# Decoder layer on eight cores: input chunks in tensors of their own in HBM

## The chip, the cores and the metric

The kernel runs on all 8 cores of one Trainium2 chip, with one program and no traffic between the cores. The metric is the device time of one execution, in microseconds, of the slowest core. Each core has its own copy of the inputs in HBM. Cores 0 to 3 are one die, 4 to 7 the other.

## What is computed

One decoder layer on x of 4 batches x 512 tokens x 512 features, in float32, cut to what matters:

```python
x = layernorm(x + softmax(causal(q @ k.T / sqrt(32))) @ v @ w_o)   # 16 heads; q, k, v = x @ w_qkv
q2, k2 = ctx @ Wq.T + bq, ctx @ Wk.T + bk                         # ctx: 512 tokens x 256
x = layernorm(x + x @ softmax(q2 @ k2.T).T)
g, u = act_quant(x) @ ternary(w_gate).T, act_quant(x) @ ternary(w_up).T   # 512 -> 2048
x = layernorm(x + act_quant(hadamard(silu(g) * u)) @ ternary(w_down).T)   # 2048 -> 512
```

`act_quant` rounds each token to 8 bits; `ternary` scales a weight by the mean of its absolute values and rounds it to -1, 0 or 1.

## The kernel before

Two cores share a batch: each computes k and v of all 512 tokens and the rest for its own 256, as two slots of 128 rows. The order of the work is written out by hand in `layer_steps()`, one list of steps which all engines walk in the same order, each doing its part of a step. SyncE has a list of its own (L364 to L407): it issues every DMA of the kernel, on one queue.

**The first stage** projects q, k and v. The contraction over 512 features goes in four chunks of 128 (`KD = 4`). For each chunk c three transfers come in: the chunk of x (`x_raw[:, c, :]`, 128 partitions x 2 KB, L367), the v columns of the weight chunk (128 x 2 KB, L368), and its q and k columns (128 x 4 KB, L369). Each chunk is split into a rounded high part (ScalarE, L437, L441, L445) and the remainder (VectorE, L559; GpSimd at L416 for v of chunks 1 to 3), and TensorE multiplies the parts in three terms (L776 to L778): v of four row tiles, k and q of the first head group. Then the other weights of the first stage: `wx_raw`, `ctx_raw`, the two biases and the masks; ScalarE waits for the first four of these together at L448. After the projections the scores of the first head group begin (`ms`, L842): they mark the end of the first stage below.

**The later loads.** The four quarters of the gate weight (1 MB each, 128 x 8 KB) follow at once; those of the up weight when the first-stage weights have been read; `wo_raw`, `x_own` and `hadamards` after the last q and k; the four quarters of the down weight, two and two, when the gate weight and the up weight have been made ternary and their space is free (L402). ScalarE sums the absolute values of each quarter (`abs`, L461), VectorE makes it ternary (`tern`, L657 and L658), at the places that the list gives.

**Where the inputs lie.** On the host `chunks(a)` brings a matrix of n x m to [128, n/128, m]: the row of one partition holds all its chunks one behind the other. So a transfer of one chunk reads 128 rows with a pitch in HBM: 8 KB for x, 24 KB for w_qkv, 32 KB for gate, up and down, and 5.5 KB for `consts`, in which identity, Hadamard matrices and masks lie side by side. `w_o`, `wx`, `ctx_T` and `x_own` are each read whole, with no gap between their rows. In SBUF each chunk has the same place in both kernels.

Of the kernel before, what the change touches and what calls it, by code (L numbers as in the profile page):

```python
# [16 lines left out]
P = 128  # L17
B, T, D = 4, 512, 512
# [33 lines left out]
IDENT, H128, H16, MASKS = 0, P, 2 * P, 3 * P  # L52
# [3 lines left out]
def hadamard(n):  # L56
    h = np.ones((1, 1), np.float32)
    while h.shape[0] < n:
        h = np.block([[h, h], [h, -h]]).astype(np.float32)
    return h  # L60


def constants(half):

    c = np.zeros((P, NCONST), np.float32)
    row, col = np.arange(P)[:, None], np.arange(P)[None, :]
    c[:, IDENT:IDENT + P] = np.eye(P)
    c[:, H128:H128 + P] = hadamard(P)
    c[:, H16:H16 + P] = np.kron(hadamard(FT), np.eye(P // FT))
    masks = c[:, MASKS:].reshape(P, 4, 2, P)  # L70
    for s in range(SLOTS):
        masks[:, s, 0] = np.where(col > row, NEG, 0.0)
        masks[:, 2 + s, 0] = np.where(col < row, NEG, 0.0)
        masks[:, s, 1] = masks[:, 2 + s, 1] = 0.0 if PAIR_SEEN[half][s] else NEG
    return c
# [147 lines left out]
def decoder_layer(nc, io):  # L223
    mem = Memory(nc)
    steps = layer_steps()
    names = [n for n, _, part, parts in steps if part == parts - 1]
    bank_of = {n: b for n, b, _, _ in steps if b is not None}
    banks = [Order(n for n in names if bank_of.get(n) == k) for k in range(8)]
    halves = Order(n for n in names if n[0] in SPLIT)
# [5 lines left out]
    raw = [[gate_raw[:, q, :] for q in range(4)], [up_raw[:, q, :] for q in range(4)],  # L235
           [down_raw[q // 2][:, q % 2, :] for q in range(4)]]
# [7 lines left out]
    x_raw = mem.at("x_raw", mem.EXPS, [P, KD, T], F32)  # L244
    w_raw = mem.at("w_raw", mem.FFN_B, [P, KD, 3 * D], F32)
# [13 lines left out]
    masks_raw = mem.at("masks_raw", mem.FFN_B + 28, [P, 8 * P], F32)  # L259
# [9 lines left out]
    hadamards = mem.at("hadamards", mem.W_QKV + 40, [P, 2 * P], F32)  # L269
# [19 lines left out]
    ident = mem.small("ident", [P, P], F32)  # L289
# [8 lines left out]
    masks = mem.small("masks", [P, 4, 2 * P], BF16)  # L298
# [23 lines left out]
    consts_loaded, masks_loaded, ctx_loaded, own_loaded, wo_loaded = \  # L322
        (sem(f"{n}_loaded") for n in ("consts", "masks", "ctx", "own", "wo"))
    x_loaded = [sem(f"x_loaded{c}") for c in range(KD)]
    wv_loaded, w_loaded = ([sem(f"{n}_loaded{c}") for c in range(KD)] for n in ("wv", "w"))
    ffn_loaded = [[sem(f"{n}_loaded{q}") for q in range(4)] for n in ("gate", "up", "down")]
    hadamards_loaded = sem("hadamards_loaded")
# [17 lines left out]
    def wait_full(eng, name):  # L345

        eng.wait_ge(full[bank_of[name]], banks[bank_of[name]].after(name))
# [6 lines left out]
    def wait_ternary(eng, k, which):  # L354

        eng.wait_ge(ternary_ready, max(terns.after((k, q)) for q in which))
# [5 lines left out]
    with psum, nc.Block() as block:  # L362

        @block.sync  # L364
        def _(sp):
            for c in range(KD):
                sp.dma_start(x_raw[:, c, :], io["x_T"][:, c, :]).then_inc(x_loaded[c], 16)  # L367
                sp.dma_start(w_raw[:, c, 2 * D:], io["w_qkv"][:, c, 2 * D:]).then_inc(wv_loaded[c], 16)  # L368
                sp.dma_start(w_raw[:, c, 0:2 * D], io["w_qkv"][:, c, 0:2 * D]).then_inc(w_loaded[c], 16)  # L369
            sp.dma_start(ident[:], io["consts"][:, IDENT:IDENT + P]).then_inc(consts_loaded, 16)  # L370
            sp.dma_start(wx_raw[:], io["wx"]).then_inc(ctx_loaded, 16)
            sp.dma_start(ctx_raw[:], io["ctx_T"]).then_inc(ctx_loaded, 16)
            sp.dma_start(bias[:, 0:1], io["bq"]).then_inc(ctx_loaded, 16)
            sp.dma_start(bias[:, 1:2], io["bk"]).then_inc(ctx_loaded, 16)
            sp.dma_start(masks_raw[:], io["consts"][:, MASKS:]).then_inc(masks_loaded, 16)

            def load_weights(k, *which):
                for q in which:
                    sp.dma_start(raw[k][q], io[("gate", "up")[k]][:, q, :]).then_inc(ffn_loaded[k][q], 16)

            load_weights(0, 0, 1, 2, 3)

            sp.wait_ge(v_first_ready, 1)
            sp.wait_ge(v_split_ready, KD - 1)
            sp.wait_ge(split_ready, 2 * KD)
            load_weights(1, 0, 1, 2)

            sp.wait_ge(consts_ready, N_CONSTS)
            wait_full(sp, ("xproj", 0))
            wait_full(sp, ("xproj", 1))  # L390
            load_weights(1, 3)

            wait_full(sp, ("k", NG - 1))
            wait_full(sp, ("q", NG - 1))
            sp.dma_start(wo_raw[:], io["w_o"]).then_inc(wo_loaded, 16)
            sp.dma_start(x_own[:], io["x_own"]).then_inc(own_loaded, 16)
            sp.dma_start(hadamards[:], io["consts"][:, H128:MASKS]).then_inc(hadamards_loaded, 16)
            for k in range(2):

                wait_ternary(sp, k, range(4))  # L400
                for q in (2 * k, 2 * k + 1):
                    sp.dma_start(raw[2][q], io["down"][:, q, :]).then_inc(ffn_loaded[2][q], 16)  # L402
            for s in range(SLOTS):
                sp.wait_ge(out_ready, s + 1)
                sp.dma_start(io["out"][s * P:(s + 1) * P, :], out_sb[:, s, :]).then_inc(out_stored, 16)
            sp.wait_ge(out_stored, 16 * SLOTS)
# [538 lines left out]
                    ins.then_inc(full[bank], 1)  # L945


def chunks(a):

    n, m = a.shape  # L950
    return np.ascontiguousarray(a.reshape(n // P, P, m).transpose(1, 0, 2))
# [45 lines left out]
```

## Time and profile before

| | us |
|---|---|
| median of 3 runs | 194.0 (192.21 to 197.95) |
| the profiled execution, its own time | 193.55 |
| its span from the first to the last instruction, slowest core (4) | 191.8 |
| spans of the 8 cores | 184.4 to 191.8 |
| TensorE busy on core 4 | 148.7 (78%) |
| VectorE busy | 113.3 (59%) |
| ScalarE busy | 101.2 (53%) |
| the one DMA queue of the kernel, share of 16 engines | 33.2% |

The profile is that of the slowest core. The time of the execution is 1.75 us more than its span (193.55 - 191.8); nearly all of that lies outside the instructions. In the rows below a line of a timeline gives start, duration, engine, line, operation, and in brackets how long the engine had been idle and what released it; xN is the number of instructions merged. SPq is SyncE's queue, and its duration is that of the issuing instruction, not of the transfer.

### The profile page before, as it was taken

Reading aid. Unit: us, or ns where it says so; the run is one execution under the profiler, and the core shown is the slowest. Engines: PE = TensorE matmul, PEld = TensorE weight load, DVE = VectorE, ACT = ScalarE, POOL = GpSimd, SP = SyncE. Lnnn points to the kernel's source line nnn. Section 1 sums busy time; section 2 is a strip of 40 time slices with the busy share of each in tenths; the row PEclk is TensorE's granted clock in tenths of the full one; section 3 lists DMA queues with packets and bytes.
Section 4 is the critical chain, followed back from the end, with each engine's and each line's share of the span. In section 5 each row is a group of like instructions: output and inputs, shape, how many; then the busy total and the mean of one; then the engine's idle time right before and its main releaser. Section 6 shows DMA issues by size and latency. Waiting matters only on the chain.

```text
span 191.8 us, 3325 instructions; the slowest of 8 cores (184.4 to 191.8 us)
## 1 busy us (share of the span) xinstructions
PE 148.7 (78%) x1254; PEld 119.7 (62%) x1254; DVE 113.3 (59%) x234; ACT 101.2 (53%) x201; POOL 7.4 (4%) x17
## 2 busy tenths in 40 slices
PE   7594979959879676659958097394998999968980
PEld 7473858848558555347555065334878999958770
DVE  0243626172694356396824606997458788897972
ACT  2426337347475859387755944083584536765330
POOL 0003120000000000000000002000010000000011
PEclk9998899988979999787987979879799999996999
DMA  4999889998300720000000091002920000000002
GB/s 108 164 205 363 263 286 317 337 354 362 157 5 0 270 91 0 3 0 0 0 3 0 19 374 46 3 0 65 273 103 2 3 0 3 0 0 3 0 0 109
DMA packets 5054, 20.58 MB, mean 107 GB/s; under 512 B 816, under 2 KB 1072, under 8 KB 3376
## 3 DMA queue, kind: packets, MB, share of 16 engines
q1 hardware_dynamic: 5040, 20.38, 33.2%
q8 instruction: 10, 0.16, 0.3%
q14 instruction: 4, 0.03, 0.1%
HBM read 19.86 MB, written 0.52 MB: 106 GB/s over the span
## 4 chain that ended last, share of the span: by engine, by line
PE 44%; DVE 23%; ACT 12%; DMA 7%; issue 7%; SPq 6%; POOLq 0%; POOL 0%; ACTq 0%; DVEq 0%
DMA w_raw<-w_qkv 7%; PE bank L910 6%; DVE rounded L657 5%; PE bank L891 4%; PE bank L942 4%; PE bank L776 4%; PE bank L777 4%; PE bank L778 3%; ACT exps L485 3%; PE bank L865 3%; PE bank L842 3%; ACT absolute L461 3%; PE bank L927 2%; PE bank L855 2%; PE bank L917 2%
## 5 line engine op out<-in xcount | busy, mean ns | idle before, releaser
L485 ACT ACTIVATE exps<-bank,neg_max 128x256 f32<-128x256 f32 (+1 forms) x32 | 18.1, 578 | 11.4 <-DVE neg_max L616 8.8
L616 DVE TENSOR_REDUCE neg_max<-bank 128x1 f32<-128x256 f32 (+1 forms) x32 | 15.6, 550 | 11.7 <-PE bank L845 11.7
L865 PE MATMUL bank<-probsT,v_sb 128*32 128x128 f32 x192 | 7.8, 300 | 13.6 <-ACT probsT L502 9.3
L855 PE MATMUL bank<-ident,exps 128*128 128x128 f32 x96 | 14.3, 294 | 4.0 <-ACT e_sb L476 2.1
L865 PEld LDWEIGHTS bank<-probsT,v_sb 128*32 128x32 f32 x192 | 5.6, 119 | 15.7 <-issue 13.4
L855 PEld LDWEIGHTS bank<-ident,exps 128*128 128x128 f32 x96 | 11.6, 150 | 5.8 <-ACT probsT L502 2.5
L776 PE MATMUL bank<-xT_lo,wqkv_hi 128*128 128x512 f32 (+1 forms) x32 | 12.2, 382 | 1.2 <-DVE wqkv_lo L559 1.2
L777 PE MATMUL bank<-xT_hi,wqkv_lo 128*128 128x512 f32 (+1 forms) x32 | 11.9, 371 | 0.0
L776 PE MATMUL bank<-wqkv_lo,xT_hi 128*128 128x512 f32 x16 | 8.0, 502 | 4.7 <-POOL wqkv_lo L416 2.5
L778 PE MATMUL bank<-xT_hi,wqkv_hi 128*128 128x512 f32 (+1 forms) x32 | 11.5, 359 | 0.0
L559 DVE TENSOR_TENSOR wqkv_lo<-w_raw,wqkv_hi 128x1024 fp32r<-128x1024 f32 (+1 forms) x5 | 5.6, 1117 | 9.8 <-ACT wqkv_hi L445 9.3
L502 ACT COPY probsT<-bank 128x512 f32<-128x512 f32 x16 | 8.8, 601 | 3.6 <-PE bank L855 3.6
L927 PE MATMUL bank<-hadamards,y1T 128*128 128x128 f32 x64 | 9.5, 303 | 0.4 <-ACT y1T L536 0.4
L461 ACT ACTIVATE absolute<-down_raw 128x2048 bf16<-128x2048 f32 x4 | 7.6, 1907 | 3.1 <-DMA down_raw<-down 3.1
L910 PE MATMUL bank<-x2qT,gate_t 128*128 128x128 bf16 x128 | 9.3, 233 | 0.0
L910 PE MATMUL bank<-x2qT,up_t 128*128 128x128 bf16 x128 | 9.2, 229 | 0.0
L526 ACT ACTIVATE gated<-scaled 128x512 f32<-128x512 f32 x8 | 5.0, 627 | 7.8 <-DVE scaled L713 7.8
L927 PEld LDWEIGHTS bank<-hadamards,y1T 128*128 128x128 f32 x64 | 8.5, 210 | 0.7 <-ACT y L540 0.6
L910 PEld LDWEIGHTS bank<-x2qT,up_t 128*128 128x128 bf16 x128 | 8.5, 104 | 0.6 <-issue 0.6
L917 PE MATMUL bank<-hadamards,inner 128*128 128x128 f32 x64 | 8.7, 279 | 0.0
L910 PEld LDWEIGHTS bank<-x2qT,gate_t 128*128 128x128 bf16 x128 | 8.6, 106 | 0.1
L776 PEld LDWEIGHTS bank<-xT_lo,wqkv_hi 128*128 128x128 f32 x32 | 6.9, 214 | 2.8 <-DVE wqkv_lo L559 1.6
(152 smaller groups left out, 346.8 us busy)
## 6 DMA issues: line engine op xcount, KB each, us to landing
gate_raw<-gate SPq DMA_DIRECT2D x4, 1024.0 KB, 20.3
up_raw<-up SPq DMA_DIRECT2D x4, 1024.0 KB, 19.1
down_raw<-down SPq DMA_DIRECT2D x4, 1024.0 KB, 7.7
w_raw<-w_qkv SPq DMA_DIRECT2D x4, 512.0 KB, 11.5
x_raw<-x_T SPq DMA_DIRECT2D x4, 256.0 KB, 10.6
w_raw<-w_qkv SPq DMA_DIRECT2D x4, 256.0 KB, 11.9
wo_raw<-w_o SPq DMA_DIRECT2D x1, 1024.0 KB, 6.0
ctx_raw<-ctx_T SPq DMA_DIRECT2D x1, 512.0 KB, 7.9
```

Source lines behind the costliest of these rows:

```text
L461: act.activation(absolute[min(k, 1)][:], raw[k][q], ACT.Abs, accum_out=abs_sum[:, k, q:q + 1]).then_inc(summed, 1)
L485: act.activation(exps[s][:, j, :], src[:, 0:Q if s == 0 else T], ACT.Exp, bias=neg_max[:, g, s, j:j + 1], accum_out=sums_of[:, g, s, j:j + ...
L616: dve.tensor_reduce(neg_max[:, g, s, j:j + 1], src[:, 0:Q if s == 0 else T], AX_X, ALU.max, negate=True).then_inc(max_ready, 1)
L657: link(dve.tensor_scalar(steps_of[:], raw[k][q], w_scale[:, k:k + 1], 1.0, ALU.mult, ALU.min))
L776: pe.matmul(out, lhs[0], rhs[1], start=start, stop=False)
L777: pe.matmul(out, lhs[1], rhs[0], start=False, stop=False)
L778: return pe.matmul(out, lhs[0], rhs[0], start=False, stop=stop)
L855: ins = pe.transpose(out[:, at:at + P], exps[s][:, j, pos * P:(pos + 1) * P], ident[:])
L865: pe.matmul(out[DH * j:DH * (j + 1), 0:P], v_sb[:, pos, head * DH:(head + 1) * DH], probsT[s][:, j, pos * P:(pos + 1) * P], start=pos == 0 ...
L910: ins = pe.matmul(out[:, j * P:(j + 1) * P], weight[:, c, (4 * n + j) * P:(4 * n + j + 1) * P], x2qT[:, s, c * P:(c + 1) * P], start=c == ...
L917: ins = pe.matmul(out[:, j * P:(j + 1) * P], inner[:, n, j * P:(j + 1) * P], h128, start=True, stop=True)
L927: ins = pe.matmul(out[:, j * P:(j + 1) * P], y1T[:, n % 2, j * P:(j + 1) * P], h16, start=True, stop=True)
```

## The change

Every chunk that one DMA reads becomes a tensor, or an outermost slice of one, with no gap between its rows. `w_qkv` is cut into `w_v` ([4, 128, 512]) and `w_qk` ([4, 128, 1024]); `x_T`, `gate`, `up` and `down` get the chunk as their first axis; `consts` is cut into `ident`, `hadamards` and `masks`. The order of the DMAs, what they write, their sizes, the semaphores, and all work of the other engines stay as they are. `parts` runs on the host ahead of the kernel.

```diff
@@ the sync engine's list @@
             for c in range(KD):
-                sp.dma_start(x_raw[:, c, :], io["x_T"][:, c, :]).then_inc(x_loaded[c], 16)
-                sp.dma_start(w_raw[:, c, 2 * D:], io["w_qkv"][:, c, 2 * D:]).then_inc(wv_loaded[c], 16)
-                sp.dma_start(w_raw[:, c, 0:2 * D], io["w_qkv"][:, c, 0:2 * D]).then_inc(w_loaded[c], 16)
-            sp.dma_start(ident[:], io["consts"][:, IDENT:IDENT + P]).then_inc(consts_loaded, 16)
+                sp.dma_start(x_raw[:, c, :], io["x_T"][c]).then_inc(x_loaded[c], 16)
+                sp.dma_start(w_raw[:, c, 2 * D:], io["w_v"][c]).then_inc(wv_loaded[c], 16)
+                sp.dma_start(w_raw[:, c, 0:2 * D], io["w_qk"][c]).then_inc(w_loaded[c], 16)
+            sp.dma_start(ident[:], io["ident"]).then_inc(consts_loaded, 16)
...
-            sp.dma_start(masks_raw[:], io["consts"][:, MASKS:]).then_inc(masks_loaded, 16)
+            sp.dma_start(masks_raw[:], io["masks"]).then_inc(masks_loaded, 16)
...
-                    sp.dma_start(raw[k][q], io[("gate", "up")[k]][:, q, :]).then_inc(ffn_loaded[k][q], 16)
+                    sp.dma_start(raw[k][q], io[("gate", "up")[k]][q]).then_inc(ffn_loaded[k][q], 16)
...
-            sp.dma_start(hadamards[:], io["consts"][:, H128:MASKS]).then_inc(hadamards_loaded, 16)
+            sp.dma_start(hadamards[:], io["hadamards"]).then_inc(hadamards_loaded, 16)
...
-                    sp.dma_start(raw[2][q], io["down"][:, q, :]).then_inc(ffn_loaded[2][q], 16)
+                    sp.dma_start(raw[2][q], io["down"][q]).then_inc(ffn_loaded[2][q], 16)
@@ the host's layout @@
+def parts(a):
+
+    return np.ascontiguousarray(a.transpose(1, 0, 2))
...
-        "w_qkv": chunks(np.asarray(L0_attn_w_qkv)),
+        "w_v": parts(w_qkv[:, :, 2 * D:]),
+        "w_qk": parts(w_qkv[:, :, 0:2 * D]),
...
-        "gate": chunks(np.asarray(L0_ffn_w_gate).T),
-        "up": chunks(np.asarray(L0_ffn_w_up).T),
-        "down": chunks(down).reshape(P, 4, 2048),
+        "gate": parts(chunks(np.asarray(L0_ffn_w_gate).T)),
+        "up": parts(chunks(np.asarray(L0_ffn_w_up).T)),
+        "down": parts(chunks(down).reshape(P, 4, 2048)),
...
-            "x_T": chunks(tiles.reshape(T, D).T),
+            "x_T": parts(chunks(tiles.reshape(T, D).T)),
...
-            "consts": constants(half),
+            "ident": np.ascontiguousarray(consts[:, IDENT:IDENT + P]),
+            "hadamards": np.ascontiguousarray(consts[:, H128:MASKS]),
+            "masks": np.ascontiguousarray(consts[:, MASKS:]),
```

## Rows read from the trace of the kernel before

**Rows 1.** Spans of the cores: the fastest and the slowest.

```profile
core 0: 184.4 us, clock 0.943
core 4: 191.8 us, clock 0.910
```

**Rows 2.** The page's DMA rows, core 4, in 40 slices of 4.8 us.

```profile
DMA  4999889998300720000000091002920000000002
GB/s 108 164 205 363 263 286 317 337 354 362 157 5 0 270 91 0 3 0 0 0 3 0 19 374 46 3 0 65 273 103 2 3 0 3 0 0 3 0 0 109
DMA packets 5054, 20.58 MB, mean 107 GB/s; under 512 B 816, under 2 KB 1072, under 8 KB 3376
```

**Rows 3.** Chain of waits, core 4: start, duration, what.

```profile
12.41 13.04 DMA w_raw<-w_qkv
25.48 1.06 ACT wqkv_hi L445
26.57 1.24 DVE wqkv_lo L559
```

**Rows 4.** Timeline of SyncE's queue, core 4.

```profile
1.17 0.42 SPq L368 DMA_DIRECT2D w_raw<-w_qkv  x1
...
3.89 2.57 SPq L367 DMA_DIRECT2D x_raw<-x_T  x1
...
61.07 0.33 SPq L395 DMA_DIRECT2D wo_raw<-w_o  x1
```

**Rows 5.** Timeline of ScalarE, core 4.

```profile
25.48 1.05 ACT L445 CAST wqkv_hi<-w_raw 128x1024 fp32r<-128x1024 f32 x1 [0.69 <-DMA w_raw<-w_qkv]
29.88 0.62 ACT L448 CAST wx_hi<-wx_raw 128x512 fp32r<-128x512 f32 x1 [3.35 <-DMA bias<-bk]
```

**Rows 6.** Timeline of TensorE, core 4: matmuls after a wait, and the first scores.

```profile
7.91 0.77 PE L776 MATMUL bank<-wqkv_lo,xT_hi 128*128 128x512 f32 x1 [2.22 <-DVE wqkv_lo L559]
...
17.26 0.58 PE L776 MATMUL bank<-wqkv_lo,xT_hi 128*128 128x512 f32 x1 [2.47 <-POOL wqkv_lo L416]
...
27.85 0.50 PE L776 MATMUL bank<-xT_lo,wqkv_hi 128*128 128x512 f32 x1 [1.19 <-DVE wqkv_lo L559]
...
40.74 0.39 PE L842 MATMUL bank<-qk_lo,qk_hi 32*128 32x256 f32 x4 [1.94 <-issue]
```

**Rows 7.** Timelines of core 0: first matmul, last chunk's cast, first scores.

```profile
10.44 0.76 PE L776 MATMUL bank<-wqkv_lo,xT_hi 128*128 128x512 f32 x1 [4.74 <-DVE wqkv_lo L559]
...
19.95 1.05 ACT L445 CAST wqkv_hi<-w_raw 128x1024 fp32r<-128x1024 f32 x1 [0.65 <-DMA w_raw<-w_qkv]
...
35.98 0.39 PE L842 MATMUL bank<-qk_lo,qk_hi 32*128 32x256 f32 x4 [1.94 <-issue]
```

**Rows 8.** Stretches of core 0: busy time by engine, granted clock, DMA share, GB/s.

```profile
4.00:8.00 4.00, 1.69 (x8) 1.40 (x7) 0.69 (x1) 0.62 (x1) 0.00 (x0) 1.00 0.89 112
8.00:12.00 4.00, 1.56 (x4) 1.30 (x5) 1.40 (x2) 2.40 (x4) 0.00 (x0) 1.00 0.98 362
```

**Rows 9.** Stretches of core 4, the same columns.

```profile
8.00:12.00 4.00, 4.00 (x10) 3.17 (x11) 1.23 (x1) 1.05 (x1) 0.00 (x0) 1.00 0.98 157
12.00:16.00 4.00, 2.79 (x10) 2.08 (x8) 0.69 (x1) 1.24 (x2) 0.15 (x1) 1.00 0.94 272
...
28.00:40.00 12.00, 10.80 (x54) 8.88 (x54) 5.25 (x8) 6.40 (x12) 0.00 (x0) 1.00 1.00 334
64.00:68.00 4.00, 2.24 (x24) 1.57 (x24) 0.92 (x5) 4.00 (x11) 0.00 (x0) 1.00 0.98 373
113.00:115.00 2.00, 2.00 (x6) 0.82 (x5) 0.18 (x1) 1.66 (x2) 0.00 (x0) 0.99 1.01 426
```

**Rows 10.** Timeline of ScalarE, core 4, at the down weight.

```profile
138.23 1.91 ACT L461 ACTIVATE absolute<-down_raw 128x2048 bf16<-128x2048 f32 x1 [2.24 <-DMA down_raw<-down]
```

**Rows 11.** The down weight's tile, core 4: duration ns, first and last start us.

```profile
L461 ACT ACTIVATE absolute<-down_raw x4: 1894/1910/1913, 126.5 to 141.6; 128x2048 bf16<-128x2048 f32 x4
...
L657 DVE TENSOR_SCALAR rounded<-down_raw,w_scale x4: 1276/1277/1286, 155.8 to 166.6; 128x2048 int16<-128x2048 f32 x4
```

**Rows 12.** The page's DMA issues: count, KB each, median us to landing.

```profile
gate_raw<-gate SPq DMA_DIRECT2D x4, 1024.0 KB, 20.3
```

More of the change, by code:

```diff
@@ L962 @@
     down = np.asarray(L0_ffn_w_down).T.reshape(FT, FT, P // FT, D).transpose(1, 0, 2, 3).reshape(FF, D)
+    w_qkv = chunks(np.asarray(L0_attn_w_qkv))
     same = {
-        "w_qkv": chunks(np.asarray(L0_attn_w_qkv)),
+        "w_v": parts(w_qkv[:, :, 2 * D:]),
+        "w_qk": parts(w_qkv[:, :, 0:2 * D]),
         "w_o": chunks(np.asarray(L0_attn_w_o)),
@@ L975 @@
         b, half = divmod(core, SHARE)
+        consts = constants(half)
         tiles = x[b].reshape(TT, P, D)[list(TILE_ORDER[half])]
```

## The prediction

> **What bounds the kernel now.** I read the spans of the cores first, because the program is the same on all eight and only the data differ: they end 7.4 us apart [rows 1]. Then the page's two DMA rows: the engines are busy from the start to about 48 us, but in the first two slices they move 108 and 164 GB/s where later slices of the same phase have 337 to 362 [rows 2]. So the start is where transfers are slow. The chain of waits on the slowest core says whether that matters: it runs through the transfer of the weight chunk for 13.04 us, then into the cast, the remainder and the matmul of the last chunk [rows 3]. After that no DMA of length stands in it. The first stage is bound by the landing of x and w_qkv, and the rest by the hand-written order of engine work.
>
> What a late landing costs is read from two cores. On core 4 the last q and k columns are cast at 25.48 and the scores begin at 40.74 [rows 5, 6]; on core 0 these are 19.95 and 35.98 [rows 7]. The difference of the landings is 5.5 us and that of the scores 4.8 us, and the cores end 7.4 us apart [rows 1]: from the first scores to the end core 0 needs 184.4 - 35.98 = 148.4 and core 4 needs 191.8 - 40.74 = 151.1. A microsecond gained at the last chunk is therefore worth about one at the end, less where TensorE becomes the bound, and core to core the tail scatters by 2 to 3 us.
>
> Core 4's first stage holds three waits of TensorE for data: 2.22 before the first matmul, 2.47 and 1.19 later [rows 6]. At 27.85 it goes on without a break to the scores, so what lands after the last weight chunk (the small weights, for whose biases ScalarE waits until 29.88 [rows 5]) is hidden under about 10 us of matmuls.
>
> **The change part by part.** What does not change: a transfer writes 128 rows in SBUF of 2, 4 or 8 KB each. The packets say how they are made: there are 35 transfers of 128 rows, 4480, and 16 more for each, 560, which with the 14 packets of instructions make the 5054 of the page [rows 2]. One row is one packet, also for `w_o`, which is read whole. So the number and sizes of the packets stay the same, and only the addresses from which they are read move. SyncE's issuing instructions may get shorter: 0.42 for a chunk with a pitch, 0.33 for the whole `w_o` [rows 4]. That is at most 0.09 x 3 = 0.3 us on the first chunk; from the seventh on SyncE is held up for 2.57 by the transfers ahead [rows 4], so there it is worth nothing. I put it at 0, with 0.3 of gain as the other bound.
>
> The first stage reads 4 x (256 + 256 + 512) KB = 4.19 MB of x and w_qkv. On core 4 it has landed by 25.48, so over 24.7 us from the first issue it came at 170 GB/s. This is the one term that can move the time. Two bounds for it:
> - Upper bound of the gain: the rate that both cores of each pair keep up later, 334 GB/s while gate and up load [rows 9]. Then 4.19 MB need 12.5 us, and the last chunk is in by 15. TensorE becomes the bound: core 0 has no wait for data after its first matmul and needs 35.98 - 10.44 = 25.5 us from there to the scores [rows 7]. From core 4's own first matmul at 7.91 [rows 6] that gives scores at 33.4, which is 7.3 us earlier, and a time of 193.55 - 7.3 = 186.2.
> - The other bound: the pitch of the rows has nothing to do with the slow start, and the gain is 0, or the new addresses are worse (a rival below).
>
> Which of these is nearer? Two readings say the second. First, a pitch can be compared with none in one row size. `w_o`, `x_own` and `hadamards`, of which the first two are read whole, move at 373 GB/s; the first pair of the down weight, with rows of 8 KB at a pitch of 32 KB, moves at 426 [rows 9]. The pitch costs nothing there. Second, core against core: from 8 to 12 us core 0 moves 362 GB/s [rows 8], core 4 157 [rows 9]. Both are then in chunks 0 to 2 of the same tensors with the same pitches and row sizes. And core 0 itself moved 112 GB/s in the 4 us before [rows 8], with its DMA engines 89% busy. The same layout is slow and fast within one core, in a time of 4 us, so what is slow is a time and not a layout: the slow stretch ends on core 0 at about 8 us, and on core 4 at about 12, from where it moves 272 GB/s with still the same transfers [rows 9]. I take a gain of 0 for this term, and keep 7.3.
>
> What the trace shows of long pitches is the row of the down weight just named. The Trainium skill speaks to the same point (DMA: Bandwidth & Descriptors, "Latency and other measured facts"): it reports that copies lose rate when the rows' pitch is a large power of two, about half at 4 MiB, while 512 KiB still ran at nearly the full rate. With the pitches of 8 to 32 KB here that rule would give no gain, and the time would be that of my sum; its advice to lay tiles out contiguously would, taken alone, promise one.
>
> **The other transfers.** Gate and up land some 20 us after their issue (gate: [rows 12]), because they queue behind each other; their first reader that could wait, the sums of absolute values, is never held up by them, since no transfer of theirs stands in the chain of waits. The gain is 0. For the down weight ScalarE does wait, 2.24 before its third quarter [rows 10], but its last sum, which starts at 141.6 and takes 1.9, ends at 143.5, and the ternary steps that use them start only at 155.8 [rows 11]; that cover is 12 us. If it were gone a quarter would cost at most those 2.24. `w_o`, `x_own` and `hadamards` are issued from 61.07 [rows 4], beside work that does not need them, and no wait for them stands in the chain. The three cuts of `consts` are read by work that follows the last chunk. All 0.
>
> **The sum.** Profiled time 193.55 (span 191.8 and 1.75 around it); first stage -0 (bounds -7.3 and the rival's +5); issuing -0; later loads -0. This gives 193.5, within the spread of the runs and 0.5 below their median of 194.0. About 2% of the time, 3.9 us, is what a measurement of this kernel can tell from no change.
>
> **The rivals.**
> A, the pitch is what makes the start slow. At the start the sixteen engines go through the same transfers in step, and with a pitch of 8 or 24 KB and chunks of 2 KB they all ask for the same quarter of each 8 KB; without gaps they ask for all of it. For it: the slow stretch is the one with rows of 2 KB, which the stretches at 373 and 426 GB/s do not test [rows 9], and the engines are 98% busy while moving 157 GB/s, so the packets are slow and not missing. Against it: core 0 at 362 GB/s with the same rows [rows 8]. Its price: at least core 0's course on all cores, scores 4.8 us earlier, 188.8; at most 186.2. I take 187.5. Two of TensorE's three waits would go and the first stay.
>
> B, the new addresses are worse. A chunk of x now lies in one block of 256 KB where it was spread over 1 MB, and a chunk of v columns in 256 KB where it was spread over 3 MB. If such a block is served by fewer parts of the memory, sixteen engines crowd on it, and the stretch that now ends by about 12 us goes on through all chunks. At core 4's rate of 157 GB/s [rows 9] the 4.19 MB need 26.7 us and land at 27.4, 2 us later; at core 0's slowest, 112 [rows 8], they need 37.4 and land 12.7 later. It decides from +3.9 us on, that is from landing at 29.4 or a mean rate below 146 GB/s. I take +5, a time of 198.5. Against it: `w_o` and `x_own`, blocks of 1 MB and 512 KB, move at 373 GB/s [rows 9].
>
> C, the change does not do what it says: some rows are cut or joined otherwise and the packet count differs. With the 5054 packets explained by rows of SBUF I see no way to it.
>
> An outer limit for A: core 4's pair loads at 334 GB/s each [rows 9]. The Trainium skill (HBM Reference, "Specifications (TRN2)") gives about 358 GB/s per core when both of a pair stream. By that the 4.19 MB would take 11.7 us in place of 12.5, which changes nothing where TensorE is the bound.
>
> **How the numbers follow.** My forecast, no effect on the start: 0.60, with 191.5 to 196 as its own range, from the spread of the runs. A: 0.25, all of it faster by over 2% or just at that. B: 0.13, nearly all of it slower by over 2%. C: 0.02, counted with no change. Faster 0.25, within 2% 0.62, slower 0.13. The range reaches from the middle of A, 187.5, to 197, which leaves out half of A and most of B, about 0.2.
>
> **What would show it.** In the profile after: 5054 packets again; the first two slices still near 108 and 164 GB/s; the cast of the last q and k columns on the slowest core at 24 to 27 us; TensorE with one to three waits of 1 to 2.5 us in the first stage; scores at 39 to 42. A is right if every core has its last chunk by 20 us and the slices from 5 us on show over 300 GB/s. B is right if the slices up to 30 us stay under 200. The prediction is wrong if core-to-core differences in landing vanish, since these are what I read as proof that layout is not the cause.

## The result and the profile after

The changed kernel takes 186.44 us (median of 4 runs, 186.26 to 186.60) against 194.15 (192.21 to 197.95) for the one before: a ratio of 0.9635, with a 95% interval of 0.9563 to 0.9706, so 3.6% faster. The prediction of 193.5, no change to be measured, was wrong. Rival A, which had a chance of 0.25 and a price of "at most 186.2", is what happened in place and in size; its mechanism is tested below. Ratios here and below, and the times of the experiments, leave out executions in which one die ran long at a lower granted clock or which took over 1.5% more than the fastest of the same kernel (here the one of 197.95). The profiled execution took 186.6, with a span of 184.8 and so 1.8 around it, as before.

The spans of the cores, fastest and slowest, which answer to [rows 1]: 3.7 us apart where they were 7.4.

```profile
core 0: 181.1 us, clock 0.952
core 4: 184.8 us, clock 0.916
```

The page's DMA rows of core 4, in slices of 4.6 us, beside [rows 2]. The slow start is 135 and 244 GB/s in place of 108 and 164; the packets are the same 5054, in the same sizes.

```profile
DMA  5899899997006300000000750001900000000003
GB/s 135 244 327 331 302 340 351 348 344 291 18 0 244 130 0 0 4 0 0 0 4 0 215 241 4 0 0 35 411 12 0 4 4 0 0 0 4 0 0 113
DMA packets 5054, 20.58 MB, mean 111 GB/s; under 512 B 816, under 2 KB 1072, under 8 KB 3376
```

The chain of waits, beside [rows 3]: the transfer in it is now that of the third chunk, 10.03 us in place of 13.04.

```profile
4.95 10.03 DMA w_raw<-w_qk
15.00 1.06 ACT wqkv_hi L445
16.09 1.24 DVE wqkv_lo L559
```

SyncE's queue, beside [rows 4]. The seventh transfer, which was held up for 2.57, is issued in 0.60.

```profile
1.16 0.43 SPq L368 DMA_DIRECT2D w_raw<-w_v  x1
...
3.53 0.60 SPq L367 DMA_DIRECT2D x_raw<-x_T  x1
```

ScalarE and TensorE of core 4, beside [rows 5, 6]. The first x chunk is cast at 3.51 (5.23 before, from the same view), the last q and k columns at 18.58 (25.48), and the scores begin at 34.06 (40.74). The first cast before and then the changed kernel's rows:

```profile
5.23 0.62 ACT L437 CAST xT_hi<-x_raw 128x512 fp32r<-128x512 f32 x1 [3.21 <-DMA x_raw<-x_T]
```

```profile
3.51 0.62 ACT L437 CAST xT_hi<-x_raw 128x512 fp32r<-128x512 f32 x1 [1.49 <-DMA x_raw<-x_T]
...
7.56 1.05 ACT L445 CAST wqkv_hi<-w_raw 128x1024 fp32r<-128x1024 f32 x1 [2.64 <-DMA w_raw<-w_qk]
...
18.58 1.05 ACT L445 CAST wqkv_hi<-w_raw 128x1024 fp32r<-128x1024 f32 x1 [0.65 <-DMA w_raw<-w_qk]
21.73 0.62 ACT L448 CAST wx_hi<-wx_raw 128x512 fp32r<-128x512 f32 x1 [2.10 <-DMA bias<-bk]
```

```profile
9.93 0.50 PE L776 MATMUL bank<-xT_lo,wqkv_hi 128*128 128x512 f32 x1 [0.59 <-DVE wqkv_lo L559]
12.73 0.47 PE L776 MATMUL bank<-wqkv_lo,xT_hi 128*128 128x512 f32 x1 [1.49 <-POOL wqkv_lo L416]
17.37 0.50 PE L776 MATMUL bank<-xT_lo,wqkv_hi 128*128 128x512 f32 x1 [0.61 <-DVE wqkv_lo L559]
...
34.06 0.41 PE L842 MATMUL bank<-qk_lo,qk_hi 32*128 32x256 f32 x4 [1.94 <-issue]
```

Stretches of core 4, beside [rows 9] (last column GB/s): 299 from 8 to 12 us, where it was 157, and 368 where it was 272. The rate of the gate and up loads, 345 beside 334, changes little.

```profile
4.00:8.00 4.00, 3.90 (x15) 3.27 (x15) 1.39 (x2) 1.18 (x3) 0.00 (x0) 1.00 0.86 195
8.00:12.00 4.00, 2.65 (x12) 1.73 (x10) 1.92 (x2) 2.05 (x4) 0.68 (x1) 1.00 1.03 299
12.00:16.00 4.00, 3.27 (x14) 2.74 (x15) 1.83 (x2) 3.10 (x5) 2.06 (x2) 1.00 1.02 368
28.00:40.00 12.00, 10.06 (x55) 7.99 (x54) 4.54 (x9) 6.40 (x15) 0.00 (x0) 0.86 1.00 345
```

The difference is made in the first stage. On core 4 the scores come 6.7 us earlier and the end 7.0; from the scores to the end it is 150.7 us, before 151.1. Over all eight cores the last chunk's cast starts at 18.0 to 18.6 (before 19.95 to 26.1) and the scores at 34.0 to 35.1 (before 35.4 to 41.3). From 8 to 12 us three cores of the kernel before moved 353 to 364 GB/s, one 239 and four 129 to 157; in the changed kernel all eight moved 289 to 320.

### The profile page after: what moved, and what is told of

Same layout as the page of the kernel before. It is cut to its first block, busy times and chain, and to the rows that moved or that the text cites. A ratio compares the mean times of both kernels' runs of the same rounds, so it can differ in the third digit from the quotient of the medians.

```text
span 184.8 us, 3325 instructions; the slowest of 8 cores (181.1 to 184.8 us)
## 1 busy us (share of the span) xinstructions
PE 145.2 (79%) x1254; PEld 116.0 (63%) x1254; DVE 112.3 (61%) x234; ACT 101.4 (55%) x201; POOL 7.6 (4%) x17
## 2 busy tenths in 40 slices
DMA packets 5054, 20.58 MB, mean 111 GB/s; under 512 B 816, under 2 KB 1072, under 8 KB 3376
## 4 chain that ended last, share of the span: by engine, by line
PE 49%; DVE 23%; ACT 12%; issue 6%; DMA 5%; SPq 2%; POOLq 0%; POOL 0%; ACTq 0%; DVEq 0%
PE bank L910 6%; DMA w_raw<-w_qk 5%; PE bank L891 5%; PE bank L776 4%; PE bank L777 4%; PE bank L778 4%; DVE rounded L657 4%; PE bank L865 4%; PE bank L942 4%; ACT exps L485 3%; PE bank L842 3%; ACT absolute L461 3%; PE bank L855 3%; PE bank L927 3%; PE bank L917 3%
## 5 line engine op out<-in xcount | busy, mean ns | idle before, releaser
L485 ACT ACTIVATE exps<-bank,neg_max 128x256 f32<-128x256 f32 (+1 forms) x32 | 18.1, 580 | 11.3 <-DVE neg_max L616 8.8
L616 DVE TENSOR_REDUCE neg_max<-bank 128x1 f32<-128x256 f32 (+1 forms) x32 | 15.6, 550 | 11.7 <-PE bank L845 11.7
L865 PE MATMUL bank<-probsT,v_sb 128*32 128x128 f32 x192 | 8.6, 323 | 13.9 <-ACT probsT L502 9.3
L865 PEld LDWEIGHTS bank<-probsT,v_sb 128*32 128x32 f32 x192 | 6.0, 126 | 16.1 <-issue 13.7
L777 PE MATMUL bank<-xT_hi,wqkv_lo 128*128 128x512 f32 (+1 forms) x32 | 11.4, 356 | 0.0
L891 PE MATMUL bank<-aT,x1T 128*128 128x512 f32 x16 | 9.1, 725 | 0.0
L881 PE MATMUL bank<-wo_raw,oT 128*128 128x512 f32 x16 | 8.9, 712 | 0.0
L910 PE MATMUL bank<-x2qT,up_t 128*128 128x128 bf16 x128 | 8.5, 219 | 0.0
L910 PE MATMUL bank<-x2qT,gate_t 128*128 128x128 bf16 x128 | 8.3, 219 | 0.0
L910 PEld LDWEIGHTS bank<-x2qT,up_t 128*128 128x128 bf16 x128 | 7.7, 98 | 0.6 <-issue 0.6
## 6 DMA issues: line engine op xcount, KB each, us to landing
up_raw<-up SPq DMA_DIRECT2D x4, 1024.0 KB, 19.7
```

What stands on the lines that cost most here:

```text
L485: act.activation(exps[s][:, j, :], src[:, 0:Q if s == 0 else T], ACT.Exp, bias=neg_max[:, g, s, j:j + 1], accum_out=sums_of[:, g, s, j:j + ...
L616: dve.tensor_reduce(neg_max[:, g, s, j:j + 1], src[:, 0:Q if s == 0 else T], AX_X, ALU.max, negate=True).then_inc(max_ready, 1)
L777: pe.matmul(out, lhs[1], rhs[0], start=False, stop=False)
L865: pe.matmul(out[DH * j:DH * (j + 1), 0:P], v_sb[:, pos, head * DH:(head + 1) * DH], probsT[s][:, j, pos * P:(pos + 1) * P], start=pos == 0 ...
L891: ins = pe.matmul(out[:, :], x1T[:, c, s * P:(s + 1) * P], aT[:, c, :], start=c == 0, stop=c == TT - 1)
L910: ins = pe.matmul(out[:, j * P:(j + 1) * P], weight[:, c, (4 * n + j) * P:(4 * n + j + 1) * P], x2qT[:, s, c * P:(c + 1) * P], start=c == ...
```

## The experiments

All runs are on 8 cores. A time here is the median of one to three executions, so the verdicts rest on when the last chunk is cast and when the scores begin in the profile, where eight cores of one execution speak. "The cast" is that of the last q and k columns, as the range over the eight cores. Times are to be read by their ratios: the kernel before took 192.0 us beside `first_only`, `x_only`, `w_only` and `padded`, 192.8 beside `pad_8k`, `pad_256`, `one_window` and `one_per_chunk`, and 193.6 beside the last four kernels.

**Which tensors.** Three kernels make part of the change.

```diff
 first_only: x_T, w_v and w_qk as changed; gate, up, down and consts as before
 x_only:     x_T as changed; all else as before
 w_only:     w_v and w_qk as changed; all else as before
```

> Only x and w_qkv get the new layout; gate, up, down and the constants keep the pitch of before. If the first stage is the whole effect, as rival A has it, the time is that of the changed kernel, 186.4 within 1, with the last chunk's cast by 18.6 on every core and the first scores at 34 to 35. If a good part came from the later loads, the time is 188 or more.

> Only x gets the new layout; w_qkv keeps its pitch of 24 KB. x is a quarter of the bytes of the first stage (1.05 of 4.19 MB). If each transfer pays for its own pitch, about a quarter to a third of the gain comes, 191.5 to 192.5. If the pitch of x, a power of two at 8 KB, is what hurts, nearly all of it, 186.5 to 188. If the spread of the weight over 3 MB is what hurts, none, 193 to 194.

> Only w_qkv gets the new layout; x keeps its pitch of 8 KB. If each transfer pays for its own pitch, two thirds to three quarters of the gain, 188 to 189. If the weight is the cause, all of it, 186.5 to 187. If the pitch of x is the cause, 192 or more.

| | cast, us | scores, us | time, us | ratio to before, 95% |
|---|---|---|---|---|
| first_only | 17.7 to 18.6 | 33.7 to 36.4 | 189.3 | 0.972 to 0.997 |
| x_only | 19.4 to 21.3 | 35.1 to 37.1 | 188.7 | 0.967 to 0.998 |
| w_only | 18.3 to 20.7 | 35.3 to 36.9 | 188.9 | 0.965 to 0.998 |

x and w_qkv together land as in the changed kernel. Either alone brings more than half of that on the worst core: its cast goes from 26.1 to 21.3 with x and to 20.7 with the weight, with both to 18.6. The three times don't separate the kernels; 189.3 is not "186.4 within 1", and 188.7 for x alone lies in none of the three ranges that were expected of it. The two differ in where they help. With x alone the first x chunk is cast at 3.5 to 4.3 on all cores; with the weight alone it comes at 5.7 to 7.0 on seven of eight (3.8 on one), and core 4 keeps a slow stretch. Core 4 of w_only, the first cast and the stretch from 8 to 12 us:

```profile
6.10 0.62 ACT L437 CAST xT_hi<-x_raw 128x512 fp32r<-128x512 f32 x1 [4.08 <-DMA x_raw<-x_T]
```

```profile
8.00:12.00 4.00, 3.35 (x8) 2.73 (x9) 1.73 (x2) 1.17 (x2) 0.00 (x0) 0.50 0.91 152
```

`first_only` was run once more at the end (`first_again`).

**Spread or pitch.** Three kernels keep the layout of before and only lengthen each partition's row in HBM by zeros (SyncE's slices are rewritten to read the same rows).

```diff
+def padded(a):                       # 512 floats (2 KB), 2048 (8 KB) or 64 (256 B)
+    out = np.zeros((P, a.shape[1] * a.shape[2] + 512), np.float32)
+    out[:, :-512] = a.reshape(P, -1)
+    return out
...
-            "x_T": chunks(tiles.reshape(T, D).T),
+            "x_T": padded(chunks(tiles.reshape(T, D).T)),
```

> The layout of before with 2 KB of zeros behind each partition's row, so that the pitch is 10 KB for x and 26 KB for w_qkv: spread as before, but row after row starts in another quarter of an 8 KB block. If rival A's mechanism holds (all engines ask for the same quarter of 8 KB at once), the slow start goes away and the time is 186.5 to 188. If the spread itself is the cause, the time stays at 193 to 194 with core 4 moving under 200 GB/s from 8 to 12 us.

> The layout of before with 8 KB of zeros behind each partition's row: pitch 16 KB for x, 32 KB for w_qkv. As in the run with 2 KB of zeros the pitch is another one and the rows are as spread, but every row still starts in the same quarter of an 8 KB block. If the pitch as a multiple of 8 KB is the cause, the slow start stays: 191.5 to 194.5, last chunk's cast at 20 to 26. If any change of the pitch of 24 KB helps, 187 to 188.

> The same with 256 bytes of zeros: pitch 8.25 KB for x, 24.25 KB for w_qkv. 128 rows then run four times through the 8 KB. If what counts is that the rows of one transfer fall evenly on an 8 KB block, the time is that of the 2 KB pad, 186.5 to 188, with the last chunk's cast by 19. If the parts of the memory are coarser than 1 KB and it matters that consecutive rows of one engine fall on different ones, part of the slow start stays: 189 to 192.

| | pitch of x, w_qkv | cast, us | scores, us | time, us | ratio to before, 95% |
|---|---|---|---|---|---|
| padded | 10, 26 KB | 18.0 to 19.1 | 33.7 to 34.6 | 187.3 | 0.963 to 0.983 |
| pad_8k | 16, 32 KB | 18.1 to 20.3 | 34.4 to 38.2 | 189.2 | 0.972 to 0.998 |
| pad_256 | 8.25, 24.25 KB | 19.7 to 21.8 | 35.6 to 37.1 | 189.1 | 0.960 to 1.005 |

Core 4 of the kernel padded by 2 KB, first cast and the first 12 us:

```profile
3.71 0.62 ACT L437 CAST xT_hi<-x_raw 128x512 fp32r<-128x512 f32 x1 [1.69 <-DMA x_raw<-x_T]
```

```profile
0.00:4.00 4.00, 2.94 (x14) 2.94 (x15) 0.17 (x1) 1.58 (x2) 0.34 (x6) 1.00 0.54 134
4.00:8.00 4.00, 2.93 (x11) 2.47 (x11) 1.39 (x2) 0.94 (x2) 0.00 (x0) 1.00 0.87 219
8.00:12.00 4.00, 4.00 (x16) 3.17 (x15) 1.83 (x2) 2.55 (x4) 1.34 (x1) 1.00 0.98 305
```

Two KB of zeros between rows that stay as spread as before bring the landing of the changed kernel within 0.5 us, and 187.3 where the kernel before took 192.0. So reading one block without gaps is not what helps: getting away from pitches of 8 and 24 KB is. But the simple form of rival A's mechanism doesn't fit `pad_8k`. There every row still starts in the same quarter of an 8 KB block, and yet the first x chunk is cast at 3.7 to 4.1 and the rest lands by 20.3; 189.2 lies between the two ranges expected, 187 to 188 and 191.5 to 194.5. With 256 bytes of zeros the rows fall evenly on 8 KB, and that isn't enough either: the first x chunk is cast at 3.4 to 3.9, but the last columns only at 19.7 to 21.8. Both take away the slow start and leave a part of the cost. A pitch of 16 KB for x and 32 KB for the weight is not as bad as one of 8 and 24 KB, but not free.

**More of the bad pitch.** The changed kernel, chunks apart, but every row of x, v and q/k at a pitch of 8 KB (`"x_T": wide(parts(...))`, a tensor of [4, 128, 2048] of which each chunk fills the first 512 or 1024 columns).

> The changed kernel (each chunk apart from the others), but with every row of x and of the weight at a pitch of 8 KB from the one before it, so that all rows of x and v columns start in the first quarter of an 8 KB block and those of q and k cover its first half. Before, the chunks of one tensor took turns in the four quarters. If one quarter serves a core at some 90 GB/s (core 4's first 4 us before were at 81), the first quarter has 1.05 MB of x, 1.05 of v and half of 2.1 of q and k, 3.15 MB: the last chunk lands at 30 to 38 us and the time is 198 to 206. If the separation of the chunks is what helps, it is 186 to 188.

The time is 195.4 (ratio 0.998 to 1.032), the cast at 18.7 to 26.8, the scores at 36.6 to 43.7. The start is slower than in the kernel before (first q and k columns cast at 10.8 to 12.8, before 8.7 to 10.2); in time the two are not told apart. So the separation of the chunks doesn't help where the pitch is 8 KB throughout. What it is worth by itself isn't shown, as the weight's pitch went from 24 to 8 KB in the same step. The time is also short of the 198 to 206 that the simple mechanism gave. Core 4:

```profile
0.00:4.00 4.00, 2.94 (x14) 2.95 (x15) 0.17 (x1) 1.28 (x1) 0.34 (x6) 1.00 0.22 35
4.00:8.00 4.00, 1.04 (x8) 0.85 (x7) 0.69 (x1) 0.62 (x1) 0.00 (x0) 0.95 1.00 117
8.00:12.00 4.00, 2.27 (x6) 1.82 (x6) 0.69 (x1) 0.62 (x1) 0.00 (x0) 0.50 0.88 232
```

From 4 to 8 us the DMA engines are 100% busy at 117 GB/s: no packet is missing, each takes long. TensorE's granted clock is 0.50, the lower level of 1.2 GHz, from 8 to 12 us, after a stretch in which it was busy for 1.04 of 4 us.

**The cost by itself.** A kernel that only loads: four transfers of 128 rows, wait, next case.

```diff
+for turn in range(2):
+    for k, (row, pitch) in enumerate(CASES):
...
+        for b in range(BLOCKS):
+            sp.dma_start(land[:, b, 0:n], src[b * P:(b + 1) * P, 0:n]).then_inc(landed[k][b], 16)
+        for b in range(BLOCKS):
+            sp.wait_ge(landed[k][b], 16 * (turn + 1))
```

> The disputed cost by itself: this kernel does nothing of the layer and writes zeros. On all 8 cores SyncE issues four transfers of 128 rows each, waits for the four, and goes on to the next case, through 15 pairs of row size and pitch (2 KB rows at 2, 8, 10, 16, 24, 26, 32 and 4 KB; 4 KB rows at 4, 8, 24, 26 and 32; 8 KB rows at 8 and 32), then all of them a second time. Without any effect a case of 1 MB takes some 2 us plus 3 us at 350 GB/s. If a pitch that is a multiple of 8 KB is slow for rows under 8 KB, as rival A has it, 2 KB rows at 8, 16, 24 and 32 all take 2 to 4 times as long as those at 2, 10 and 26, and 4 KB rows at 8, 24 and 32 up to twice as long as those at 4 and 26. If only some pitches are slow (the run with 16 and 32 KB was faster than the kernel before), 8 and 24 are slow and 16 and 32 are not. If the pitch has no effect when transfers go one case at a time, all cases of one row size agree within 20%, and the cause is in the mix of tensors at the start. If first reads of a region are what is slow, the second turn is faster than the first in the cases with a long pitch.

The page's median times from issue to landing, core 1, for rows of 4 KB:

```profile
land<-row4k_pitch4k SPq DMA_DIRECT2D x8, 512.0 KB, 6.3
land<-row4k_pitch8k SPq DMA_DIRECT2D x8, 512.0 KB, 8.0
land<-row4k_pitch24k SPq DMA_DIRECT2D x8, 512.0 KB, 6.2
land<-row4k_pitch26k SPq DMA_DIRECT2D x8, 512.0 KB, 5.9
land<-row4k_pitch32k SPq DMA_DIRECT2D x8, 512.0 KB, 5.6
```

The same row of all eight cores, as a mean: 5.98 us without gaps, 7.39 at 8 KB, 6.19 at 24, 5.73 at 26 and 5.76 at 32. For rows of 2 KB: 4.15 without gaps, 4.55 at 4 KB, 4.59 at 8, 4.00 at 10, 3.86 at 16, 4.08 at 24, and 3.83 at 26 and 32. Rows of 8 KB take 9.69 without gaps and 9.31 at 32 KB. So 8 KB is the worst pitch for 4 KB rows, by 24% over none; for 2 KB rows a pitch of 8 KB costs 11% and one of 4 KB 10%. A pitch of 24 KB costs 4% or nothing, so of what was expected "8 and 24 are slow and 16 and 32 are not" holds without the 24. And padded rows are not slower than rows without gaps. Nor is a first read the cause: on the second pass the cases with a pitch of 8 KB are slow again.

These medians count the queueing behind one another and the fast part of a case too. The rates show more. Core 3, 2 KB rows without gaps, at 8 KB and at 10 KB, the first 2 us of each case:

```profile
1.80:3.80 2.00, 0.13 (x1) 0.00 (x0) 1.00 0.83 266
8.80:10.80 2.00, 0.00 (x0) 0.00 (x0) 1.00 0.82 85
15.70:17.70 2.00, 0.00 (x0) 0.00 (x0) 1.00 0.94 266
```

And 4 KB rows on the second pass: 8 us at a pitch of 8 KB, then 4 us at one of 26 KB.

```profile
181.30:183.30 2.00, 0.00 (x0) 0.00 (x0) 1.00 0.93 184
183.30:185.30 2.00, 0.00 (x0) 0.00 (x0) 1.00 0.88 164
185.30:187.30 2.00, 0.00 (x0) 0.00 (x0) 1.00 0.88 291
187.30:189.30 2.00, 0.00 (x0) 0.00 (x0) 1.00 0.99 406
...
200.70:202.70 2.00, 0.00 (x0) 0.00 (x0) 1.00 0.58 117
202.70:204.70 2.00, 0.00 (x0) 0.00 (x0) 1.00 1.00 408
```

Over the eight cores 2 KB rows move 142 GB/s (177 on the second pass) in their first 2 us at a pitch of 8 KB, 270 (239) without gaps and 254 (208) at 10 KB. For 4 KB rows on the second pass the means in steps of 2 us are 209, 191, 325, 311 at 8 KB and 156, 395, 420, 75 at 26 KB. So the slow start appears with one tensor alone, and it ends while every row in hand still has the bad pitch. On that pass the cores are up to 11 us apart, each timed from its own first instruction, which is more than a case is long; nothing here shows that the slow start needs all cores in the same case.

**The twelve transfers of the first stage, alone.** In ten turns about 40 us apart, each in one layout, in two orders. VectorE's count releases each turn, so it begins within 0.7 us on all cores, each timed from its own first instruction; how far apart these are isn't in the traces.

```diff
+for turn, (layout, letter) in enumerate(ORDER):
+    if turn:
+        sp.wait_ge(zeroed, SLOT * turn)
...
+    # the 12 transfers of L367 to L369 from this layout's tensors, then a wait for all of them
```

> Nothing of the layer, zeros written: only the twelve transfers of x and w_qkv, back to back as at the start of the layer, in ten turns 30 to 35 us apart, on all 8 cores in step. Turns: before, changed, before and changed again from the same tensors, padded (10 and 26 KB), x alone changed, w alone changed, pitches of 16 and 32 KB, then before and changed from tensors not read until then. If the layout is slow whenever all cores read in step, every turn of before takes 18 to 24 us from its first issue to its last landing and every changed one 14 to 16. If it is slow only at the start of the program, the first turn takes over 18 and all later ones agree within 1 us. If what is slow is the first read of a region spread wide, turns 1 and 9 are slow and turn 3 is not.

> The same with the turns in another order: changed, before, both again from the same tensors, pitches of 16 and 32 KB, w alone, x alone, padded, changed and before from new tensors. If layout in step decides: changed 14 to 16 in turns 1, 3 and 9, before 18 to 24 in turns 2, 4 and 10. If the start of the program decides: turn 1 is the slow one, though less than 18, and the others agree. If first reads of a wide region decide: turns 2 and 10 slow, turn 4 not.

Core 3 in the second order (changed first, then before): the first 2 us of each turn, and the stretch from 16 to 22 us into it, when a good layout is done.

```profile
1.80:3.80 2.00, 1.44 (x3) 0.00 (x0) 1.00 0.94 291
17.80:23.80 6.00, 4.60 (x6) 0.00 (x0) 1.00 0.00 0
42.40:44.40 2.00, 1.44 (x3) 0.00 (x0) 1.00 0.91 214
58.40:64.40 6.00, 4.60 (x6) 0.00 (x0) 1.00 0.34 105
```

The means of these rows over the eight cores, GB/s, in the order of the turns (first run; second run):

| layout | first 2 us | 16 to 22 us in |
|---|---|---|
| before | 136, 137, 178; 149, 151, 130 | 26, 32, 19; 49, 36, 46 |
| changed | 258, 279, 272; 264, 268, 250 | 3, 0, 0; 0, 1, 0 |
| padded (10, 26 KB) | 260; 249 | 1; 0 |
| x alone changed | 260; 250 | 11; 12 |
| w alone changed | 135; 123 | 15; 9 |
| 16 and 32 KB | 213; 229 | 21; 12 |

From the first packet to the last the DMA records of the eight cores give a mean of 17.0 to 18.5 us for a turn of before, 15.1 to 15.9 for a changed one, 15.6 and 16.1 for a padded one, and 16.7 to 17.0 for the other three. That is less than the 18 to 24 expected for the layout of before, but it is the slow one in each of its six turns: the first in the program or the fourth, from tensors just read or from new ones. The start of the program is not slow by itself, nor is a first read. The rate of the first 2 us goes by the pitch of x. Each of the two tensors costs 1.2 to 1.3 us in the mean of the cores, 2.3 together, and up to 5 on the worst core. Pitches of 16 and 32 KB keep 1.2 of the 2.3, though alone they cost nothing measurable; why is open. In the second turn of the second order the cores took from 15.5 to 20.6 us with the old layout.

**What makes 2 or 3 us into 7 in the layer.** One wait added, to the kernel before and to the changed one.

```diff
+            for c in range(KD):
+                sp.wait_ge(w_loaded[c], 16)
             load_weights(0, 0, 1, 2, 3)
```

> The kernel before, with one wait added: SyncE issues the gate weight only when all four q and k chunks have landed. The transfers alone take 17 to 18.5 us in this layout. If the gate loads behind them are what makes the layer's first stage still slower (engines that are ahead go on to gate and take bandwidth from those behind), the last chunk's cast comes at 19.5 to 21 on all cores (20 to 26 before), the scores at 35.5 to 37, and the time is 188 to 190. If they have no part, the casts stay at 20 to 26 and the time at 192 to 194.

> The changed kernel with the same wait. The transfers alone take 15.1 to 15.9 us, so the last chunk's cast can come at 17.3 to 17.8 in place of 18.0 to 18.6, and the time is 185.8 to 186.6. If the later gate loads are missed by the sums of absolute values, it is slower than 187.

> The changed kernel once more, beside the others on this chip: 186 to 187.

> The new layout for x and w_qkv alone, once more. If the first stage is the whole effect it agrees with the changed kernel within 1 us; if the layout of gate, up, down and the constants has a part, it is over 1 us slower.

| | cast, us | time, us |
|---|---|---|
| hold_before | 19.2 to 23.8 | 191.1 |
| hold_after | 17.8 to 18.6 | 191.4, one execution |
| after_again | 17.5 to 19.0 | 187.2, one execution |
| first_again | 17.4 to 18.8 | 188.2 (187.8 and 188.6) |

Holding the gate loads back takes the worst core's cast from 26.1 to 23.8 and the mean of the cores from 23.0 to 21.5 (18.2 in the changed kernel). The reading is that engines that were ahead had gone on to the gate weight while others still had rows of the last chunks. It is a part, about 2 us, from one profile of each; the cast is neither at the 19.5 to 21 that would make it the whole nor where it was, and the ratio to before, 0.973 to 1.006, doesn't separate it from nothing. The worst core of the transfers alone would land at 1.8 + 20.6 = 22.4, so about 1 us stays unexplained. In the changed kernel the wait gives nothing at the cast, which isn't at the 17.3 to 17.8 expected, and its time can't be judged from its one execution. first_again lands as the changed kernel does and takes 0.6 to 1.4 us longer than the single execution of that beside it. Whether the new layout of gate, up, down and the constants has a part of under 1.5 us is open.

**A further step.** The changed kernel, with x, v, q and k columns of chunks 1 to 3 side by side, one transfer of 1 MB each.

```diff
+            for c in range(1, KD):
+                sp.dma_start(xw_raw[:, c, :], io["xw"][c - 1]).then_inc(x_loaded[c], 16)
```

> The changed kernel, with x, v, q and k columns of chunks 1 to 3 side by side in one tensor and read by one transfer of 1 MB each (rows of 8 KB without gaps; raw x moves next to the weight in SBUF). Fewer packets: 128 in place of 384 per chunk. If the packets' cost still counts, the last chunk's cast comes 0.5 to 1 us sooner than in the changed kernel (18.0 to 18.6) and the time is 185.5 to 186.4. Against it: x and v of a chunk now land only with its q and k, up to 1.5 us later, which could cost TensorE that much once: up to 188.

The cast is at 18.4 to 19.4, not 0.5 to 1 us sooner, and the time 187.7 (ratio to before 0.959 to 0.991): no gain over the changed kernel. With 128 packets per chunk in place of 384 the chunk lands no sooner, so in a good layout the number of packets did not count.

## Why the prediction was wrong

**The step that failed** is the first-stage term, sized at 0 where it measured 6.7 us on core 4: the two readings by which 0 was chosen over the other bound, "7.3 us earlier, 186.2".

- "A pitch can be compared with none in one row size": the only long pitch in that comparison was the down weight's, 32 KB with rows of 8 KB [rows 9]. Rows of 2 KB at 8 KB and of 4 KB at 24 KB, as in the first stage, were not in it. The text of rival A says that those stretches don't test it, and I still let them decide.
- "What is slow is a time and not a layout": core 0 at 112 and then 362 GB/s [rows 8], core 4 at 157 [rows 9]. The rows were right and the conclusion was not. The turns of the transfers alone show the slow first 2 us each time that the old layout starts, 40 or 300 us into the program too, and never with the new one. And 4 KB rows at a pitch of 8 KB, alone, go from 209 and 191 to 325 GB/s with no change of tensor or pitch. A layout's cost can end by itself, on one core sooner than on another. The prediction named the sign that would refute this reading, that the cores' differences in landing vanish, and they did: 18.0 to 18.6 where it was 19.95 to 26.1. What ends it isn't shown: in `one_window` core 4, with a pitch of 8 KB throughout, goes from 35 and 117 to 232 GB/s and then stays near 200.

The other bound hit to 0.2 us partly by luck. It had the last chunk in by 15, at 334 GB/s; it is cast at 18.58, and 4.19 MB over the 17.8 us since the first issue are 235 GB/s. It took the first matmul at 7.91 and 25.5 us from there to the scores; these were 5.79 and 28.3, and the two misses nearly cancel.

The Trainium skill (DMA: Bandwidth & Descriptors, "Latency and other measured facts") reports, for rows of 16 KiB, nearly the full rate at a pitch of 512 KiB and a loss from 2 MiB on. In the runs here rows of 4 KB at 8 KB took 7.39 us in place of 5.98; for such rows the measurement decides. Its advice in the same place, to pad the pitch or lay tiles out without gaps, held in both forms.

**Rival A's mechanism** was right in its place, the pitch at the start. Its detail, all engines in one quarter of 8 KB, doesn't account for the rest: by it pitches of 16 and 32 KB should cost as much as 8 and 24, and they cost about half (1.2 of 2.3 us in the turns); by it 256 bytes of zeros should take the cost away, and they leave the last cast at 19.7 to 21.8. Why 8 KB is the worst stays open, and was not tried beyond the pitches named.

**What held.** The packets: 5054 again. The exchange rate: 6.7 us at the scores gave 7.0 at the end. The issuing instructions: the new form takes 0.43 where the old took 0.42; the 2.57 of the seventh went to 0.60, as the transfers ahead moved sooner, and that is no gain of its own. The down weight: ScalarE still waits for it, and VectorE's ternary steps still start 149.0 - 138.1 = 11 us after the last sum has ended (its start, 136.2, plus 1.9; both rows stand below). That the first chunk's issue, `consts` and the later loads are near 0 is borne out to within 1.5 us. "TensorE becomes the bound" held only in part: three waits of 0.59, 1.49 and 0.61, or 2.7 us, are left in the 28.3. What ended the longest was GpSimd's remainder of v.

```profile
L461 ACT ACTIVATE absolute<-down_raw x4: 1893/1912/1913, 121.2 to 136.2; 128x2048 bf16<-128x2048 f32 x4
L657 DVE TENSOR_SCALAR rounded<-down_raw,w_scale x4: 1277/1278/1286, 149.0 to 159.8; 128x2048 int16<-128x2048 f32 x4
```

**Rival B** (blocks without gaps are worse) is refuted: every changed turn was faster than all turns of other layouts in its run, but for two that took under 0.4 us longer than the padded one.

## What to carry to other kernels

When the first transfers of a kernel move at half the later rate with their engines busy, look at the pitch of their rows in HBM early; the test is small, 2 KB of zeros behind each row here. A comparison clears a pitch only for the row size that it was made with, and a slow stretch that ends by itself can still belong to the layout. Where a late load leads into an unbroken run of matmuls, a microsecond at its landing is one at the end.

## What the runs showed of the hardware

- Read by 8 cores, rows of 4 KB at a pitch of 8 KB land after 7.39 us against 5.98 without gaps and 5.73 at 26 KB; rows of 2 KB after 4.59 at 8 KB and 4.55 at 4 KB against 4.15 and 3.83. Pitches of 16, 26 and 32 KB cost nothing in that run, but in the twelve transfers of the first stage 16 and 32 KB cost 1.2 us of about 16.
- The cost lies at the beginning of a sequence and can end by itself. With x rows of 2 KB at 8 KB the first 2 us of a turn move 123 to 178 GB/s in place of 249 to 279; in cases of one pitch alone it is 142 and 177 in place of 270 and 239.
- A median time to landing hides most of that: the same 2 KB rows at 8 KB are 11% slower by it.
- It hurts unevenly. The eight cores of one turn took 15.5 to 20.6 us from the old layout, and 15.1 to 16.3 from the changed one in the turn before; the time of a kernel is that of the worst.
